# A transformer block pair on one Trainium2 core: block 0's middle in halves, early buffers placed anew, block 2's front moved before the first full round

## The edit

Block 0's middle is worked in two halves of two tiles: each half has its own projection (`first_project`), residual and moments, normalising, transposes, query and scores. The steps of `first` and `second` are put in another order on each engine. The early keys are written by ScalarE straight into their masked form, and the first sequence's keys are copied by GpSimd rather than loaded back. Buffers are placed anew: the context, the first key and value weights, keys and values lie in the arena at 8192 and up, where the MLP weights' load goes; that load is issued after the values are stored. x of block 1 is loaded into x itself near the start, x of block 2 within the fill. The MLP weights are rounded and split in four pieces instead of two. The end of `second` has the transposes and query of block 1's middle and the transposes and qk projections of block 2's front, which `full(2)` no longer has; `full(2)` has its scores ahead of its projection. The order of the banks follows TensorE's list.

```diff
         ada_rest = cols(arena, 4096, KC, 6 * C)
-        v_out = [cols(arena, 4096 + KC * 6 * C, B, C),
+        v_out = [cols(arena, 9216, B, C),
                  w_last[:].rearrange("p a k n -> p (a k n)").rearrange("p (b n) -> p b n", b=B)]
+        srcT = [cols(arena, 11264, KC, B * LC), rden[:, 0, :].rearrange("p (k n) -> p k n", k=KC)]
         ctx_rows = rden[:, 1, :].rearrange("p (t n) -> p t n", t=B // 2)
         gate_in, row_in = (negm3[:].rearrange("p t r n -> p (t r n)")[:, i * C:(i + 1) * C] for i in range(2))
         gate_out = top[:].rearrange("p h n -> p (h n)")
+        keys_out = [cols(arena, 10240, KC, B * P).rearrange("p k (b n) -> p k b n", b=B),
+                    cols(xin[:].rearrange("p t n -> p (t n)"), 0, KC, B * P).rearrange("p k (b n) -> p k b n", b=B)]
 
...
-            load(m1_in, wv("w_m1"), s_m1_in)
+            load_x(1, x[:, 1], s_x1)
...
+            sp.wait_ge(s_vals, 2)
+            load(vbd_d[0], v_out[0], s_vals_stored)
+            sp.wait_ge(s_keys_stored, 16)
             sp.wait_ge(s_vals_stored, 16)
+            load(m1_in, wv("w_m1"), s_m1_in)
             load_values(0, 0)
+            sp.wait_ge(s_keys, 2)
+            load(kbd_d[1], keys_out[1], s_keys_stored)
             sp.wait_ge(s_vals, 4)
             load(vbd_d[1], v_out[1], s_vals_stored)
-            drained_wait(sp, ("y", 1, 0, 1))
-            load_x(1)
             sp.wait_ge(s_keys_stored, 32)
             load_keys(1, 0)
+            load_x(2, xin[:])
             sp.wait_ge(s_vals_stored, 32)
             load_values(1, 0)
...
+            layer_rstd(1, 1)
+            gate_weight(0, 0)
             add_bias(1, 0)
-            gate_weight(0, 0)
+            first_half_rstd()
+            pool.wait_ge(s_keys, 1)
+            nc.gpsimd.tensor_copy(kbd0[:], keys_out[0][:, :, 0, :]).then_inc(s_k[0], 16)
+            subtract_max(0, 0)
             layer_rstd(2, 0)
 
-            layer_rstd(1, 1)
             add_bias(2, 0)
+            gate_weight(1, 0)
             add_bias(1, 1)
-            subtract_max(0, 0)
-            gate_weight(1, 0)
-            pool.wait_ge(s_m1_round, KC)
-            for k in range(KC):
-                nc.gpsimd.tensor_tensor(m1_low[:, k, :], m1_in[:, k, :], w_m1[:, k, :], ALU.subtract).then_inc(s_m1_split, 1)
             subtract_max(0, 1)
+            for i in range(2 * KC):
+                pool.wait_ge(s_m1_round, i + 1)
+                k, part = i // 2, slice(i % 2 * HID, (i % 2 + 1) * HID)
+                nc.gpsimd.tensor_tensor(m1_low[:, k, part], m1_in[:, k, part], w_m1[:, k, part], ALU.subtract).then_inc(s_m1_split, 1)
             gate_weight(2, 0)
             subtract_max(0, 2)
             subtract_max(0, 3)
             layer_rstd(2, 1)
+            layer_rstd(1, 2)
...
-                take_scores(0)
+                take_scores(0, (1,))
                 project_qk(1)
-                topk_exp(0, 0)
+                topk_exp(0, 1)
                 act.wait_ge(s_m1_in, 16)
-                for k in range(KC):
-                    nc.scalar.activation(w_m1[:, k, :], m1_in[:, k, :], ACT.Copy).then_inc(s_m1_round, 1)
+                for i in range(2 * KC):
+                    k, part = i // 2, slice(i % 2 * HID, (i % 2 + 1) * HID)
+                    nc.scalar.activation(w_m1[:, k, part], m1_in[:, k, part], ACT.Copy).then_inc(s_m1_round, 1)
                 window(1, 0)
                 window(1, 1)
-                topk_exp(0, 1)
                 self_denominator(1, 0)
                 window(1, 2)
                 self_denominator(1, 1)
                 topk_exp(0, 3)
+                modulated(2, 1)
+                query(1)
+                front_in(2)
+                project_qk(2)
...
+            def first_middle_moments(u):
+
+                residual(1, 0, u)
+                drained_wait(dve, ("y", 1, 0, u))
+                moments_of(2, x[:, 0], range(2 * u, 2 * u + 2))
+                own.wait()
+                for t in range(2 * u, 2 * u + 2):
+                    i = nc.vector.bn_aggr(mv[:, 2, t, :], stats[:, 2, t, :])
+                i.then_inc(s_mv[2] if u else s_mv_half, 1)
+
+            def first_middle_normalise(u):
+
+                dve.wait_ge(s_rstd[2] if u else s_rstd_half, 1)
+                for t in range(2 * u, 2 * u + 2):
+                    nc.vector.tensor_scalar(xh[:, t, :], x[:, 0, t, :], mv[:, 2, t, 0:1], rstd[:, 2, t:t + 1],
+                                            ALU.subtract, ALU.mult).then_inc(s_xh[2], 1)
...
+                dve.wait_ge(s_rstd[0], 1)
+                normalise_tiles(0, ctx_rows, ctx_rows, B // 2)
+                window_max(0, 0)
+                gates()
+                window_max(0, 1)
+                first_moments(1)
                 dve.wait_ge(s_rows, 16)
                 take_values(0, 0)
                 take_values(0, 1)
-                window_max(0, 0)
-                window_max(0, 1)
-                dve.wait_ge(s_rstd[0], 1)
-                normalise_tiles(0, ctx_rows, ctx_rows, B // 2)
-                early_keys(0)
+                other_modulations()
+                window_divide(0, 0)
+                window_divide(0, 1)
                 window_max(0, 2)
-                window_divide(0, 0)
-                gates()
-                other_modulations()
+                first_middle_moments(0)
+                first_middle_normalise(0)
                 window_max(0, 3)
+                dve.wait_ge(s_so_gate_stored, 2 * 16)
+                dve.wait_ge(s_gate_stored, 4 * 16)
+                nc.vector.memset(negm3[:].rearrange("p t r n -> p (t r n)"), 0.0)
+                topk(0, 0, (0, 1))
+                window_divide(0, 2)
+                window_divide(0, 3)
                 early_values(0, 0)
-                window_divide(0, 1)
+                first_middle_moments(1)
+
+            def second():
+                topk(0, 0, (2,))
+                first_middle_normalise(1)
                 early_values(0, 1)
-                window_divide(0, 2)
-                early_keys(1)
-                window_divide(0, 3)
+                topk(0, 0, (3,))
+                normalise(1, 1, ("TU", 1))
+                topk(0, 0, (4,))
+                topk(0, 1, (0, 1))
                 early_values(1, 0)
-                residual_moments(1, 0)
+                topk(0, 1, (2, 3))
                 early_values(1, 1)
-                dve.wait_ge(s_gate_stored, 6 * 16)
-                nc.vector.memset(negm3[:].rearrange("p t r n -> p (t r n)"), 0.0)
-                normalise(2, 0, (1, 0))
-
-            def second():
-                first_moments(1)
-                normalise(1, 1, (2, 0))
-                topk(0, 0, (0, 1, 2))
+                topk(0, 1, (4,))
                 take_values(1, 0)
                 take_values(1, 1)
-                topk(0, 0, (3,))
                 window_max(1, 0)
-                topk(0, 0, (4,))
                 window_max(1, 1)
-                topk(0, 1, (0, 1))
+                topk(0, 2, (0,))
                 window_max(1, 2)
-                topk(0, 1, (2,))
+                topk(0, 2, (1,))
                 window_divide(1, 0)
                 window_max(1, 3)
-                topk(0, 1, (3, 4))
+                topk(0, 2, (2,))
                 window_divide(1, 1)
-                topk(0, 2, (0, 1))
+                topk(0, 2, (3,))
                 window_divide(1, 2)
-                topk(0, 2, (2,))
+                topk(0, 2, (4,))
                 window_divide(1, 3)
-                topk(0, 2, (3, 4))
+                topk(0, 3, (0,))
                 residual_moments(1, 1)
-                topk(0, 3, (0,))
+                topk(0, 3, (1,))
                 normalise(2, 1, (1, 1))
-                topk(0, 3, (1, 2, 3, 4))
+                first_moments(2)
+                topk(0, 3, (2, 3))
+                normalise(1, 2, (2, 1))
+                topk(0, 3, (4,))
 
             def full(a):
                 c, b = a - 1, a - 2
                 cross_divide(2, b)
-                first_moments(a)
+                if a > 2:
+                    first_moments(a)
                 residual_moments(2, b)
-                normalise(1, a, (2, c))
+                if a > 2:
+                    normalise(1, a, (2, c))
                 normalise(3, b, (1, a))
                 topk(c, 0, (0, 1, 2))
...
@@ -1622,41 +1749,45 @@
                 transposed(1, 0)
                 pe.wait_ge(s_wqkv, 16)
                 qk_in(0)
+                scores_for_max(0, 0)
+                gates()
+                other_modulations()
+                scores_for_max(0, 1)
+                pe.wait_ge(s_const_ready, 1)
+                window(0, 0)
                 v_in(0)
-                scores_for_max(0, 0)
-                scores_for_max(0, 1)
+                modulations_transposed()
+                window(0, 1)
+                window_values(0, 0)
+                window_values(0, 1)
+                scores_for_max(0, 2)
+                first_project(0)
```

(147 more changed lines are left out.)

166 lines of the change are left out of this document (101 added, 65 removed).

## What the kernel has to compute

```python
m = silu(mod) @ w_ada + b_ada                  # nine rows: shift, scale, gate, three times
h = ln(x) * (1 + sc_msa) + sh_msa
x = x + window_attention(h) * g_msa            # softmax(q k^T) v in windows of 128, then w_so
h = ln(x) * (1 + sc_mca) + sh_mca
s = heads(h @ w_q) @ heads(ctx @ w_kv)         # scores with 64 context keys
top_s, top_i = top_k(s, 16)
x = x + (softmax(top_s) @ v[top_i] @ w_co) * g_mca
h = ln(x) * (1 + sc_mlp) + sh_mlp
x = x + (silu(a) * b @ w_m2) * g_mlp           # a, b = split(h @ w_m1)
xq, xkv = ada_ln(x), ada_ln(ctx)               # second layer: scale and bias from silu(cond) @ Wss
out = x + softmax(q k^T) v @ Wp                # full attention on the 64 context rows
```

## Where the time went without the edit

| | before |
|---|---|
| median of 3 runs | 1036.92 us (1036.87 to 1038.70) |
| the profiled execution's own time | 1036.82 us |
| its span in the profile | 1034.7 us |
| TensorE busy | 899.1 us (87%) |
| VectorE busy | 757.4 us (73%) |
| ScalarE busy | 475.9 us (46%) |
| GpSimd busy | 218.4 us (21%) |
| chain that ended last | PE 62%, DVE 24%, ACT 8%, issue 4% |

### Profiler output for the unedited kernel

One profiled execution on the slowest core, in us unless ns is written; L12 is line 12 of the kernel. 1 busy time (PEld: TensorE's weight loads), 2 busy tenths in 40 slices (PEclk: granted clock), 3 DMA queues, 4 the chain that ended last, 5 costly groups with the idle time before them and its releaser, 6 DMA issues.

```text
span 1034.7 us, 22090 instructions
## 1 busy us (share of the span) xinstructions
PE 899.1 (87%) x8088; PEld 651.1 (63%) x8088; DVE 757.4 (73%) x3953; ACT 475.9 (46%) x792; POOL 218.4 (21%) x162
## 2 busy tenths in 40 slices
PE   5977654998999989998999999998999898767975
PEld 3754542686668756785668665875778666644763
DVE  2647876898579976998589867997599858875322
ACT  3336313634564365625563456526462554315313
POOL 1015411412040222301041305020140403120010
PEclk9998686999999999999999999999999998889989
DMA  8250010000100102000100111000100110000000
GB/s 322 100 169 11 2 42 0 18 2 2 36 23 1 53 3 78 11 2 2 41 17 1 53 34 46 11 2 2 57 2 8 47 31 1 2 1 1 21 1 21
DMA packets 29051, 32.96 MB, mean 32 GB/s; under 512 B 4320, under 2 KB 26000, under 8 KB 28688
## 3 DMA queue, kind: packets, MB, share of 16 engines
q1 hardware_dynamic: 28944, 31.55, 9.3%
HBM read 25.19 MB, written 6.36 MB: 30 GB/s over the span
## 4 chain that ended last, share of the span: by engine, by line
PE 62%; DVE 24%; ACT 8%; issue 4%; DMA 1%; POOL 1%; SPq 1%; ACTq 0%; DVEq 0%; POOLq 0%
PE bank L1312 57%; DVE left L1062 7%; DVE negm L1025 5%; DVE top L1060 4%; PE bank L1479 2%; DVE negm L1087 2%; PE bank L1330 2%; ACT arena L816 2%; ACT hT L705 2%; DVE x L999 1%; DVE stats L961 1%; DVE arena L1054 1%; DMA w_m<-in_w_ada 1%; DVE arena L1079 1%; ACT rden_self L750 1%
## 5 line engine op out<-in xcount | busy, mean ns | idle before, releaser
L630 POOL TENSOR_TENSOR eS<-arena,top 128x1024 f32<-128x1024 f32 x32 | 62.0, 1936 | 278.9 <-DVE top L1060 278.9
L1312 PE MATMUL bank<-w_m,arena 128*128 128x256 f32 x512 | 115.3, 387 | 6.1 <-issue 6.1
L1312 PEld LDWEIGHTS bank<-w_m,arena 128*128 128x128 f32 x512 | 98.6, 194 | 21.3 <-issue 6.9
L1062 DVE MATCH_REPLACE8 left<-top,left 128x64 f32<-128x64 f32 x512 | 99.9, 208 | 0.0
L1062 DVE MATCH_REPLACE8 left<-top,arena 128x64 f32<-128x64 f32 x512 | 99.8, 208 | 0.0
L601 POOL TENSOR_SCALAR veps<-mv 128x4 f32<-128x4 f32 (+1 forms) x33 | 8.1, 246 | 427.7 <-DVE mv L968 427.7
L759 ACT ACTIVATE arena<-bank 128x512 f32<-128x512 f32 x128 | 66.1, 602 | 57.5 <-PE bank L1312 57.5
L805 ACT ACTIVATE rden<-bank,chan 128x512 f32<-128x512 f32 x64 | 44.1, 689 | 102.7 <-PE bank L1312 76.8
L1312 PE MATMUL bank<-qr,w_m 128*128 128x512 f32 x256 | 82.2, 402 | 3.9 <-ACT qr L715 3.2
L1025 DVE TENSOR_REDUCE negm<-bank 128x4 f32<-128x512 f32 x128 | 78.8, 681 | 3.9 <-PE bank L1312 3.0
L1312 PE MATMUL bank<-qr,m_low 128*128 128x512 f32 x256 | 80.4, 396 | 0.0
(11 more groups left out here) (133 smaller groups left out, 1837.1 us busy)
## 6 DMA issues: line engine op xcount, KB each, us to landing
w_m<-in_w_m SPq DMA_DIRECT2D x4, 1024.0 KB, 5.7
xin<-in_x SPq DMA_DIRECT2D x4, 512.0 KB, 3.9
arena<-in_w_m SPq DMA_DIRECT2D x1, 2048.0 KB, 12.9
out<-x SPq DMA_DIRECT2D x4, 512.0 KB, 2.9
arena<-in_w_ada SPq DMA_DIRECT2D x1, 1536.0 KB, 11.3
gate<-gate_rows SPq DMA_DIRECT2D x12, 128.0 KB, 3.7
gated_bias<-gate_rows SPq DMA_DIRECT2D x12, 128.0 KB, 3.8
xin<-in_x SPq DMA_DIRECT2D x4, 384.0 KB, 3.1
```

What stands on the lines that cost most here:

```text
L630: nc.gpsimd.tensor_tensor(eS[:], S[:, t, :].rearrange("p (h n) -> p h n", h=H), top[:, :, 0:1].to_broadcast([P, H, LC]), ALU.subtract).the ...
L1062: i = nc.vector.match_replace(left[:, h, :], eight, scores, REPLACED)
L1312: return nc.tensor.matmul(dst, lhsT, rhs, start=start, stop=stop)
```

## On the chip

The edit saved 1.3% of the run time.

| | before | after |
|---|---|---|
| median | 1036.89 us (4 runs, 1031.29 to 1038.70) | 1021.48 us (4 runs, 1020.16 to 1026.07) |
| ratio, 95% interval | | 0.9868 [0.9820, 0.9917] |
| profiled execution, its span | 1036.82, 1034.7 us | 1020.16, 1018.2 us |
| last top-k step of block 0 ends | 168.62 us | 139.65 us |
| second full round starts (block 1's probabilities) | 279.48 us | 259.49 us |

The changed kernel is 15.4 us faster. In a second set of runs it had 1023.24 us against 1034.60, a ratio of 0.9884 [0.9858, 0.9909]. The kernel before had medians from 1033.21 to 1037.96 us in the four sets; kernels of different sets are therefore compared to some 5 us only.

A forecast was written before the change was run, and what follows sets the result against it. Two stretches bound the kernel: the fill, up to block 0's last top-k step at 168.64 us, and the first full round, TensorE and VectorE nearly full. 1036.9 - 16 - 6 = 1015 us, range 1003 to 1028.

The forecast's parts named there:

- 16 us gained in the fill: Fill up to block 0's last top-k step: earlier top-k lets the next round start at about 153, some 16 us gained.
- 6 in the first full round: First full round: earlier top-k of block 1 and a vanished wait of about 1.5 us, gain some 6 us.
- the second x is a bubble and an early load removes it: Fill: second x load, issued only after block 0's residual, lands at 75.72; the change loads it early.
- halves let top-k start early: Fill: block 0's first half reaches its scores before the last window; first top-k at about 61 instead of 86.5.
- VectorE ends its top-k at about 147 and TensorE turns the probabilities at about 153: End of fill: VectorE has about 86 us of work from 61; TensorE then owes block 2's projections, 7.13 us.
- The 2.5 us that I had counted on: First full round: block 1's top-k starts 16.4 us into the round instead of 18.9.
- a wait of 1.5 us: First full round: a wait of about 1.5 us falls away, within the gain of some 6 us.
- both engines nearly full: First full round behind the fill: TensorE and VectorE both nearly full.
- the pulled work's 7 us: End of fill: TensorE still owes block 2's projections, 7.13 us, behind a late normalising, before the next round.
- the low part of the MLP input stands behind block 1's top-k in VectorE's order: First full round: that part comes after top-k on VectorE, so TensorE, early, waits for it; no separate size given.
- The rival: Fill ends where it did, unhidden residual chain costs 4 us in the round: 1041 us; chance of slower 0.05.

## Afterwards

### Why the prediction held in sum and failed in one term

The prediction put the time at 1015 us, as 16 us gained in the fill and 6 in the first full round. It came to 1021.48, inside its range of 1003 to 1028. The main cause of the gain: VectorE's top-k of block 0, which paces the fill, starts at 56.9 us instead of 86.5, and the idle time of VectorE up to block 1's window maxima falls from 47.9 to 31.1 us, and up to the end of the last top-k step from 60.3 to 34.2. Both the halves and the early load are needed for it, as the kernels without them show. That gives about 22 us at the start of the first round (13.8 in a second profile of the same kernel), and nothing is added in that round.

- **The step that the second x is a bubble and an early load removes it: right.** With that load and its moments put back behind block 0's residual the kernel took 1036.13 us, all of the gain gone; issued 7 us earlier, as soon as the residual is added, 1030.01 against 1023.24. It is not the transfer alone: moments and normalising go with it into the stretch where VectorE is full.
- **The step that halves let top-k start early: right.** With all four tiles of block 0's middle taken together, and two tiles of top-k still ahead of block 1's window maxima, the top-k started at 82.1 us and the kernel took 1047.11 us, 23.9 more than the changed one and more than the kernel before. The early x and the new order need the halves. The forecast start was 61 us; the two profiles have 56.9 and 60.9.
- **The step that VectorE ends its top-k at about 147 and TensorE turns the probabilities at about 153: right to within 7.4 us.** The two profiles have 139.7 and 147.8 us for the one, 146.8 and 154.9 for the other; 7.1 us lie between them in each, where 6 were forecast. The first profile was the lucky one; 2.4 of the fill's 21.9 us came before any of this, with the first weights for the modulations, which TensorE could use at 8.3 us instead of 10.7 (9.6 in the second profile).
- **The step that failed: 6 us gained in the first full round.** The round became 1.9 us longer, 112.7 instead of 110.8 us, although some 13 us of TensorE's work had been pulled out of it. I let block 1's top-k start 16.4 us into the round instead of 18.9; it started at 19.0. I had counted from the moment that TensorE turns the probabilities and had left out that in the kernel before three of the four tiles were turned by then, in TensorE's idle time: from there on only 8 of 32 transposes were left (1.97 us, against 3.66 for all), and the first product with the values began 1.9 us into the round. With the pulled work ahead of it in TensorE's order, all 32 come late, and that product begins at 4.4. The 2.5 us that I had counted on did come behind it (14.6 us from there to the top-k instead of 17.0), so they only made up for this.
- **The rest of those 6 us: a wait of 1.5 us fell away as forecast, and was lost again.** VectorE reached the low part of the MLP input 27.0 us into the round instead of 28.6. But this subtraction then took 3.21 us instead of 1.28 beside GpSimd's additions, and TensorE, after its wait for it, had a granted clock of 0.56 from 175 to 184 us, so that over the round it was busy only 6.4 us less (98.95 instead of 105.30). With GpSimd's work moved alone the round took 110.1 us. The 2.5 and the 1.5 make 4 us; for the other 2 of the 6 the forecast gave no term. It had also called both engines nearly full in that round; in the kernel before TensorE was busy 105.3 of its 110.8 us, VectorE 86.8.
- **The larger miss is one of bookkeeping.** I took the pulled work's 7 us at the end of the fill as the price of a gain in the round. The gain isn't there, so the pull is a loss: VectorE stands idle for 14.04 us after the last top-k step. With nothing pulled ahead the second round starts 112.0 us after the end of the top-k, instead of 119.8, and the kernel took 1013.04 and 1015.85 us in two sets, against 1021.48 and 1023.24 in two others. The change would have been about 8 us better without the pull by this stretch, and 6 to 10 by the medians; by the ratios to the kernel before, 0.9755 and 0.9834 against 0.9868 and 0.9884, it is 3 to 13.
- **The step that the low part of the MLP input stands behind block 1's top-k in VectorE's order, so that TensorE waits for it: right.** In the changed kernel VectorE began it at 173.84 us, after TensorE had begun the MLP at 167.25. I had not foreseen that it would be stretched by GpSimd's additions; with these moved alone it took 1.28 us again and the kernel 1019.00 us.
- **The rival, a slower kernel because whole top-k tiles stand ahead of block 1's window maxima and the MLP weights come late:** the order did not cost what it could have, since these tiles are done in time that VectorE had idled away. The slower end came when the halves were taken away: VectorE idled 51.4 us ahead of block 1's window maxima, and the same two tiles pushed these to 116.3 us. For the MLP weights only GpSimd waits (10.30 us ahead of their split); neither VectorE nor TensorE does.

What was not tried by itself: the new places of the early buffers, the keys written by ScalarE, the MLP weights' split in four, and TensorE's new order in the first steps apart from the halves. In the kernel before, one top-k product took 5.81 us instead of 1.22 beside that split on GpSimd; in the changed kernel no product falls there. That belongs to the gain by its timing, but it is argued, not shown.

### What to carry to other kernels

Find the engine that paces a stretch, and ask of any work that is moved on another engine whether it now stands ahead of what the pacing engine waits for; idle time of the pacing engine that appears behind the move (here 14.04 us) is the price. Removing 13 us from an engine that is 87% busy over the span, and 105.3 of 110.8 us in the round itself, was worth nothing in a round that another engine's chain set. The fastest order tried here takes the first three tiles of the probabilities in TensorE's wait, puts the pulled front behind the scores and keeps GpSimd off VectorE's subtraction: 1007.93 us.

### What the runs showed of the hardware

VectorE's operations with two inputs in SBUF stretch when GpSimd adds or scales tiles beside them: two subtractions of 128x512 took 1.28 us alone and 3.21 to 4.55 us beside GpSimd's additions and scaling, while 16 maxima of 128x64 kept their 2.12 us beside the same additions. The Trainium skill, "SBUF — State Buffer", section "Who interferes with whom", says that a VectorE instruction with two SBUF inputs contends with a GpSimd instruction that reads SBUF, and one with a single SBUF input, outside the modes that take two ports, does not. The traces agree for the subtractions and the maxima, and with the GpSimd work moved the time fell to 1.28 us. The normalising of four tiles, which has one input in SBUF, stretched too, from 1.38 to 4.34 us beside an addition and a scaling; whether it runs in such a mode no run here shows. Which engine stretches differs: where VectorE's top-k product, with two inputs in SBUF, began just ahead of an addition (77.52 against 77.69 us in the changed kernel), it kept its 1.23 us, and the addition took 3.27 us instead of 2.35.

TensorE's clock differs between executions of the same code. Block 0's first half query, 8 matmuls, took 1.97 us in one profile of the changed kernel and 3.61 in another. The stretches around it, the second up to the sixth of the 8, with the busy time (and count) of TensorE's matmuls, its weight loads, VectorE, ScalarE and GpSimd, the granted clock, the DMA share and GB/s:

```profile
50.00:53.00 3.00, 1.97 (x8) 1.44 (x8) 2.02 (x4) 0.90 (x3) 0.00 (x0) 1.00 0.44 175
```

```profile
52.40:55.40 3.00, 2.36 (x6) 1.95 (x7) 1.96 (x4) 0.54 (x2) 0.00 (x0) 0.63 0.44 175
```

The granted clock is 1.00 in the one, 2.4 GHz, and 0.63 in the other, a part of the stretch at 1.2 GHz. In both TensorE had waited 1.67 us just before and had done the same work ahead of that. This is one source, of 1.6 us, of the 8 us by which two profiles of one fill differ.
